# Ten products of two constants on TensorE ahead of the context product of a two-layer decoder

**Trace summary.** How to read it: one execution, slowest core, us unless ns; L and a number is a source line. 1 busy time by engine, 2 the same in 40 slices (tenths; PEclk the granted TensorE clock), 3 DMA queues, 4 the chain that set the end, 5 groups by cost and what they waited for, 6 DMA issues and landing times.

```text
span 712.4 us, 10943 instructions
## 1 busy us (share of the span) xinstructions
PE 666.8 (94%) x3874; PEld 562.8 (79%) x3874; DVE 328.4 (46%) x956; ACT 282.8 (40%) x612; POOL 243.9 (34%) x240
## 2 busy tenths in 40 slices
PE   7989999998789999966999999999999999988997
PEld 3978979897555666555898988898888888888997
DVE  4779899985611111154121111212121212289898
ACT  5478767773412222154233333232323333520422
POOL 5055643520030000075548453543434412333211
PEclk9999999998999999997999999999999999999999
DMA  8450000001940111123201010101000005000001
GB/s 266 180 171 2 2 1 2 1 1 59 369 164 16 45 44 46 38 67 119 95 23 38 23 37 22 37 26 55 25 34 0 0 0 147 17 1 1 1 16 45
DMA packets 25050, 39.81 MB, mean 56 GB/s; under 512 B 3184, under 2 KB 17712, under 8 KB 24880
## 3 DMA queue, kind: packets, MB, share of 16 engines
q1 hardware_dynamic: 24240, 37.17, 15.9%
q0 software_dynamic: 768, 2.10, 0.9%
HBM read 33.23 MB, written 6.03 MB: 55 GB/s over the span
## 4 chain that ended last, share of the span: by engine, by line
PE 75%; DVE 12%; POOL 4%; issue 4%; ACT 3%; DMA 2%; SPq 0%; POOLq 0%; DVEq 0%; ACTq 0%
PE banks L1356 12%; PE banks L1358 11%; PE banks L1357 11%; PE banks L1565 7%; PE banks L1667 4%; PE banks L1656 4%; PE banks L1581 4%; PE banks L1449 2%; PE banks L1442 2%; PE banks L1725 2%; PE banks L1657 2%; PE banks L1668 2%; PE banks L1441 2%; PE banks L1462 1%; PE banks L1460 1%
## 5 line engine op out<-in xcount | busy, mean ns | idle before, releaser
L948 DVE TENSOR_TENSOR masked<-banks,decay 128x768 f32<-128x768 f32 x32 | 30.6, 958 | 152.7 <-PE banks L1657 152.7
L602 POOL TENSOR_TENSOR square_sum<-square_sum,squares 128x512 f32<-128x512 f32 x32 | 41.2, 1287 | 130.0 <-ACT squares L1274 130.0
L1356 PE MATMUL banks<-xh,wh 128*128 128x512 f32 x192 | 78.9, 411 | 1.4 <-DVE xl L694 1.4
L1358 PE MATMUL banks<-xh,wl 128*128 128x512 f32 x192 | 75.8, 395 | 0.0
L1357 PE MATMUL banks<-xl,wh 128*128 128x512 f32 x192 | 75.7, 394 | 0.0
L1565 PE MATMUL banks<-gu,xgT 128*128 x120 | 55.8, 609 | 1.8 <-ACT xgT L1208 1.8
L525 POOL TENSOR_TENSOR qm<-qT,headmask 128x256 f32<-128x256 f32 x64 | 39.8, 626 | 50.9 <-PE banks L1442 50.8
L955 DVE SCALAR_TENSOR_TENSOR heads<-gd,banks 128x512 f32 (+1 forms) x32 | 22.0, 687 | 63.6 <-PE banks L1668 63.6
L1274 ACT ACTIVATE squares<-banks 128x512 f32<-128x512 f32 x32 | 19.1, 598 | 64.5 <-DVE heads L955 64.5
L1565 PEld LDWEIGHTS banks<-gu,xgT 128*128 128x128 f32 x120 | 23.2, 196 | 25.6 <-issue 25.0
L1356 PEld LDWEIGHTS banks<-xh,wh 128*128 128x128 f32 x192 | 36.8, 191 | 8.1 <-DVE xl L694 1.6
(11 more groups left out here) (272 smaller groups left out, 1830.7 us busy)
## 6 DMA issues: line engine op xcount, KB each, us to landing
gu<-in_gu SPq DMA_DIRECT2D x8, 1024.0 KB, 9.7
head_raw<-in_heads SPq DMA_DIRECT2D x16, 384.0 KB, 3.1
dn<-in_dn SPq DMA_DIRECT2D x8, 512.0 KB, 9.8
v_raw<-in_vpairs SPq DMA_DIRECT2D x8, 256.0 KB, 2.7
wo<-in_wo SPq DMA_DIRECT2D x1, 2048.0 KB, 9.1
sorted_in<-zero_row SPq DMA_DIRECT2D x15, 128.0 KB, 3.6
xg<-sorted_in SPq DMA_DIRECT2D x15, 128.0 KB, 2.2
sorted_out<-yb SPq DMA_DIRECT2D x15, 128.0 KB, 1.7
```

The lines of the kernel that those rows point to most:

```text
L602: pool.tensor_tensor(square_sum[:, half], square_sum[:, half], squares[:, half], ALU.add)\
L948: dve.tensor_tensor(masked[:, p], banks[:, 4:6, 0:S + P], decay[:, ds(h, 1), :].broadcast_to([P, TB, S + P]), ALU.mult).then_inc(masked_re ...
L1356: pe.matmul(dst, lh, rh, start=first, stop=False)
L1358: return pe.matmul(dst, ll, rh, start=False, stop=last)
```

**Starting point.**

| what | value |
|---|---|
| time, median of 3 runs | 711.74 us (711.1 to 712.26) |
| profiled execution, span | 712.4 us |
| PE busy (share of the span) | 666.8 us (94%) |
| DVE busy | 328.4 us (46%) |
| ACT busy | 282.8 us (40%) |
| POOL busy | 243.9 us (34%) |
| DVE busy between 32 and 36 us | 3.99 of 4.00 us |
| PE busy between 36 and 40 us | 3.56 of 4.00 us |

**Task.**

```python
x = x + L0_attn(layernorm(x), ...)
x = x + L0_xattn(ctx_512, layernorm(x), Wq, Wk, gamma)
x = x + L0_ffn(layernorm(x), router, gate_up, down, shared...)
x = x + L1_attn(layernorm(x), slopes, w_qkv, w_gate, w_out, norm_w)
x = x + L1_xattn(ctx_512, layernorm(x), W, b)
x = x + L1_ffn(layernorm(x), Wg, W0a, b0a, W0b, b0b, W1a, b1a, W1b, b1b)

def L0_xattn(h, adj_raw, Wq, Wk, gamma_raw):      # h is the context, D = 64
    Q = h @ Wq.T ; K = h @ Wk.T                   # split into 4 heads of 16
    sim = einsum('bhnd,bhmd->bnm', Q, K) / (sqrt(16) * 4)
    threshold = top_k(sim, 76)[0][:, :, -1:]
    A = sigmoid(sim) * (sim >= threshold)
    A = (A + A.swapaxes(-1, -2)) * 0.5
    g = sigmoid(gamma_raw)
    return (1 - g) * adj_raw + g * A
```

**Modification.** TensorE's program gets ten float32 products of `ones` with `ident` (128 x 128 each) between its two first waits. They write 128 columns of PSUM bank 7, which nothing reads before other work overwrites it.

```diff
         BEFORE = 3
+        WARM = 10
...
             pe.wait_ge(consts, 1)
+            for i in range(WARM):
+                pe.matmul(ps[7][:, 0:P], ones[:], ident[:], start=True, stop=True)
             pe.wait_ge(ctx_in, 32)
             for i in range(4):
                 pe.matmul(ps[3 + i][0:C, :], xw[:, i // 2, :], ctxT[:, (i % 2) * 512:(i % 2) * 512 + 512],
```

**Forecast.** TensorE was taken to bound the first 40 us. Faster context and similarities, net of the 2.9 us delay, save about 4.3 us, first projections another 2; VectorE limits this to some 4.5, giving 707.3 us, range 705.3 to 714.6.

**After the run.** Faster: a run takes 0.78% less time than it did.

The kernel with the change takes 707.35 us (median of 11 executions, 706.09 to 708.77) where the kernel before takes 711.74 us in the same comparison. The ratio is 0.9922 with a 95% interval of 0.9898 to 0.9947, a gain of 3.8 to 7.3 us. It is faster, by about as much as was forecast. The medians are 4.39 us apart; the ratio stands for more, because two of the 11 executions of the kernel before took 717.71 and 721.20 us (the means of all are 5.8 us apart, without these two 4.4 us).

The account below looks back on a forecast made before the run.

Parts of the forecast that it names:

- The delay: At the kernel's start: the ten added products end near 7.6 us, so the context product starts 2.9 us later than 4.72 us.
- The halved work: Context product and similarities on TensorE: at the raised clock 3.5 us instead of 7.05 and 3.6 us instead of 7.19.
- the forecast's sum: Up to the first projections: faster context and similarities, net of the 2.9 us delay, save about 4.3 us.
- The moment of the rise: TensorE's start: the clock rose 4.4 us after full-array products began at 20.64 us; the burst just equals that length.
- The forecast's term of another 2 us: First projections on TensorE: they save another 2 us because they no longer run at half speed.
- VectorE taking some back: VectorE's packed top-k rounds, 32 to 36 us: they move forward only as the second batch's transposes do, some 4.5 us.
- The strongest way to the other side: Burst at the start: clock not raised or falling again; with no rise about 714.6 us; chance of slower 0.27.

**Why the prediction was right, and where a step of it was not.**

**The main cause is TensorE's clock, raised by the burst before the context's work.** In the kernel before the context product takes 7.05 us and the similarities 7.19. With ten products on all 128 rows they take 3.96 and 3.72 us, and the kernel 707.35 us, 4.39 less than the kernel before beside it. With the same ten products on 64 rows, equally long and at the same place, they take 7.08 and 7.19 us, and the kernel 715.31 us, 3.27 more than the kernel before beside it. So the clock is worth 7.7 us here: 3.3 us pay for the delay, and 4.4 us are the gain. The level is read from the pace of equal passes, because the profile's granted clock reads 1.00 in this stretch in all of these traces.

**The delay** was forecast as 2.9 us and is 3.01 us (the context starts at 7.73 instead of 4.72 us). That it lies on the path is shown from both sides. The 64-row burst, which raises nothing, costs 3.3 us by the medians (715.31 against 712.04 us), and its trace ends 3.1 us behind a trace of the kernel before whose pace doubled about as early (713.0 and 709.9 us; 2.07 and 1.85 us after the first projection). Twenty products in place of ten move the context by 2.77 us, the first projection by 2.45 and the median of the kernel by 2.87 us. An earlier context is not paid back in full: in a second trace of the change, where the similarities start 0.75 us earlier than in the first, the first projection starts only 0.40 us earlier, after a wait of 0.31 us for VectorE.

**The halved work** was forecast as 3.5 us for the context and 3.6 us for the similarities. In the first trace of the change the context takes 3.96 us, because its first pass still began at the slow pace; in a second trace, where the rise came within the burst, it takes 3.64 us. The similarities take 3.72 us in both. The first projection starts 4.2 us earlier, for a forecast of about 4.3. That this came so close is in part luck: the two products took 0.6 us more than forecast, the delay 0.1 us more, and the transposes of the first two batches, which the forecast's sum left out, took 0.65 us less (from start to start 1.05 and 0.76 us before, 0.75 and 0.41 us after).

**The moment of the rise was the step read too firmly.** The prediction took from one trace that the clock rises 4.4 us after full-array products begin, and that the burst just equals this. It counted from the first projection; four transposes that use the whole array began 0.76 us earlier. In another execution of the kernel before the pace doubled 1.85 us after the first projection, and there the first 70 us are 1.2 us shorter. The forecast's term of another 2 us, which the first projections were to save at full speed, is therefore not one number. Between the first projection and the last move of the keys the gain grows from 4.2 to 5.9 us, that is by 1.7, against the trace of before with the late rise, and only from 4.2 to 4.7 us (38.42 less 33.70), by 0.5, against the one with the early rise. The page "TensorE: Matmul & The Clock Gate" of the Trainium skill, in Part 1 on the clock gate, says that the slow level is the default that activity releases, and that the moment of the change varies by half a microsecond either way from run to run. The traces agree that it varies, but by more, with 1.85 and 4.4 us for one and the same kernel, and 15 us of passes on 64 rows did not release the slow level here.

**VectorE taking some back did not happen.** The forecast reduced about 6.3 us to 4.5 because VectorE's rounds for the largest similarities were packed and were to move forward only as much as the second batch's transposes. Those transposes start 3.86 us earlier (19.88 and 16.02 us), VectorE's move of `v` between those rounds 5.16 us earlier (39.23 and 34.07 us), and against the same trace of before 5.9 us reach the chain of waits. What VectorE delays is only the last value product. Of before:

```profile
40.06 0.36 PE L1356 MATMUL banks<-awh,xh 128*128 128x256 f32 x1 [0.51 <-DVE v L732]
...
43.47 0.46 PE L1441 MATMUL banks<-kT,qm 128*128 128x128 f32 x2 [1.74 <-POOL qm L525]
```

Of after:

```profile
34.90 0.35 PE L1357 MATMUL banks<-awh,xh 128*128 128x256 f32 x1 [1.24 <-DVE v L733]
...
37.60 0.46 PE L1444 MATMUL banks<-kT,qm 128*128 128x128 f32 x2 [1.03 <-POOL qm L526]
```

TensorE's wait for `v` grew from 0.51 to 1.24 us, but the attention scores behind it wait for GpSimd in both, and start 5.87 us earlier. The chain runs past the value product, by way of the keys that ScalarE moves from 33.70 us on, 1.2 us before TensorE resumes at 34.90 us. So the forecast of 4.4 us came out by two errors that offset each other, which is luck: the projections' share was too large for an execution with the early rise, and the deduction for VectorE was for something off the path.

**What reaches the end** differs by execution. Against the trace of before with the early rise, whose span is 709.9 us, the two traces of the change end 3.9 and 4.6 us earlier (706.0 and 705.3 us); against the one with the late rise (712.4 us) 6.4 and 7.1 us earlier. All of these traces also have spells at a lower granted clock between 165 and 345 us, where TensorE waits in between. In the trace of before with the late rise:

```profile
core 0: us, PE busy (x) PEld busy (x) DVE busy (x) ACT busy (x) POOL busy (x), PEclk, DMA share, GB/s
...
165.00:230.00 65.00, 54.60 (x225) 38.04 (x225) 23.52 (x58) 18.27 (x33) 9.38 (x10) 0.92 0.49 166
...
300.00:345.00 45.00, 31.76 (x155) 26.28 (x156) 17.85 (x41) 19.43 (x30) 25.93 (x23) 0.89 0.30 100
```

After the change, in the first trace of it and with both stretches moved to the same work, 6.0 and 6.5 us earlier:

```profile
159.00:224.00 65.00, 55.93 (x233) 39.59 (x233) 23.54 (x58) 18.86 (x35) 9.38 (x10) 0.92 0.49 166
...
293.50:338.50 45.00, 31.75 (x155) 26.30 (x156) 17.87 (x41) 19.43 (x30) 26.03 (x23) 0.89 0.29 100
```

The granted clock (the third figure from the end) is 0.92 and 0.89 in both: the change does not remove these spells. What this pair differs by stays at 5.9 us from 67 to 172 us and at about 6.5 us from 324 us to the end, so the change of the gain between 70 us and the end arises among these spells. How often an untraced execution of before has the early rise stays open, since only three were traced; that this share sets the 4.4 us between the medians is an argument from those traces.

**The strongest way to the other side**, a burst that does not raise the clock and costs its delay, is real: it is what the 64-row burst does (715.31 us, where the forecast for no rise was 714.6), and with five products the times of nine of the ten executions in the comparison fit it (712.43 to 713.81 us).

**What to carry to other kernels.**

Where TensorE starts on narrow work and waits for its first loads anyway, look at the pace of its first products: if equal products follow one another at twice their later distance, work on constants that fills the array can buy the faster level, and its price is only what it delays. Weigh the delay against the slow work that follows it: the delay of 3.0 us was paid in full here, and the slow work was 14 us long. Length matters on both sides: with five products nine of ten executions gained nothing, and twenty gave back 2.9 of the 4.4 us. And take a moment at which the clock changes from more than one trace before a sum rests on it.

**What the runs showed of the hardware that was not expected.**

Fifteen microseconds of passes on 64 rows, with weights of 64 or 128 columns and four full-array transposes (1.1 us together) between them, did not raise the clock in any of the three traces of the kernel before, nor did 4.63 us more of them ahead of these in the trace of the 64-row burst. But once ten full-array products had raised it, the same passes, with the same transposes, ran at the fast pace for the 8 us up to the first projections: context 3.64 to 3.96 us, similarities 3.72.

The moment of the rise differs between executions of one kernel, by 2.5 us before (1.85 and 4.4 us after the first projection), and with the change it came once within the burst and once in the first pass of the context.

The granted clock in the profile is not to be relied on at the start. It reads 1.00 in the first stretch of the trace of before with the late rise, where all passes run at half pace:

```profile
4.70:19.80 15.10, 15.08 (x28) 7.51 (x28) 7.74 (x29) 8.15 (x19) 6.79 (x7) 1.00 0.95 337
```

In these traces it falls below 1.00 only long behind the first rise (it is 1.00 up to 70 us in every one); until then the distance between equal products is the evidence.
